# A point-cloud graph stage: the loop over rows written out, and the key comparisons made 32 array rows high and spread

**Trace summary.** How to read it: one execution, slowest core, us unless ns; L and a number is a source line. 1 busy time by engine, 2 the same in 40 slices (tenths; PEclk the granted TensorE clock), 3 DMA queues, 4 the chain that set the end, 5 groups by cost and what they waited for, 6 DMA issues and landing times. The chain is left out here.

```text
span 3578.9 us, 97911 instructions
## 1 busy us (share of the span) xinstructions
PE 2859.4 (80%) x40312; PEld 1706.1 (48%) x40312; DVE 2407.1 (67%) x5131; ACT 1705.4 (48%) x3791; POOL 1636.9 (46%) x2077
## 2 busy tenths in 40 slices
PE   0068987688868989599874797999999999998556
PEld 0034566455644566345653343555555555553343
DVE  6558887588757878487873663777777777762452
ACT  0046666466646666366651343555555555552210
POOL 1038464666539465574640413555565555540000
PEclk6557888688867788777876899999999999999756
DMA  0101111111101111111100301000000000002001
GB/s 25 32 22 43 40 36 28 35 46 37 34 24 42 41 37 35 26 41 38 38 24 32 118 24 50 26 14 27 15 19 23 14 27 15 15 3 94 12 0 31
DMA packets 65746, 114.69 MB, mean 32 GB/s; under 512 B 21163, under 2 KB 29103, under 8 KB 61622
## 3 DMA queue, kind: packets, MB, share of 16 engines
q1 hardware_dynamic: 65270, 108.12, 10.8%
HBM read 50.48 MB, written 6.13 MB: 16 GB/s over the span
## 5 line engine op out<-in xcount | busy, mean ns | idle before, releaser
L698 POOL TENSOR_TENSOR a_x<-a_sorted,a_centre 128x240 f16<-128x240 f32 (+1 forms) x768 | 433.2, 594 | 438.9 <-PE ps L980 405.3
L792 ACT COPY a_values<-ps 128x512 f32<-128x512 f32 (+2 forms) x528 | 283.0, 574 | 260.2 <-PE ps L980 258.2
L472 POOL TENSOR_SCALAR a_perm<-g_targets,a_rank 128x512 bf16<-128x512 f16 x256 | 403.2, 1583 | 0.3
L980 PE MATMUL ps<-a_wnei,a_x 128*32 128x128 f16 (+1 forms) x11008 | 327.4, 273 | 63.6 <-ACT a_values L792 58.8
L1820 POOL TENSOR_SCALAR at_pr<-at_pr,at_sum 128x544 f32<-128x544 f32 x128 | 210.2, 1642 | 334.3 <-DVE at_sum L2019 334.3
L997 PE MATMUL ps<-a_fullT,a_values 128*32 128x32 f32 (+1 forms) x11008 | 297.5, 230 | 67.8 <-DVE a_fullT L1102 64.3
L997 PEld LDWEIGHTS ps<-a_fullT,a_values 128*32 128x32 f32 (+1 forms) x11008 | 275.9, 146 | 126.6 <-DVE a_fullT L1102 73.4
L980 PEld LDWEIGHTS ps<-a_wnei,a_x 128*32 128x32 f16 x11008 | 244.4, 110 | 111.1 <-ACT a_values L792 87.2
L809 ACT ACTIVATE a_full<-a_e,g_own 128x320 f32<-128x320 f32 (+1 forms) x576 | 266.3, 531 | 16.4 <-DVE a_e L1093 14.3
L1080 DVE TENSOR_REDUCE a_e<-ps 128x160 f32<-128x480 f32 (+1 forms) x352 | 211.9, 637 | 79.1 <-PE ps L963 75.8
L1102 DVE STREAM_TRANSPOSE a_fullT<-a_full 128x1024 f32<-128x1024 f32 x192 | 217.8, 1134 | 38.3 <-ACT a_full L809 32.5
(11 more groups left out here) (480 smaller groups left out, 7296.5 us busy)
## 6 DMA issues: line engine op xcount, KB each, us to landing
a_apart<-a_x SPq DMA_DIRECT2D x768, 64.0 KB, 2.0
g_xn<-in_ctxT SPq DMA_DIRECT2D x16, 1024.0 KB, 4.8
pl_wq<-in_wq SPq DMA_DIRECT2D x8, 1024.0 KB, 6.4
po_wo<-in_wo SPq DMA_DIRECT2D x8, 1024.0 KB, 4.8
e_wb<-in_e_wb SPq DMA_DIRECT2D x2, 1024.0 KB
ca_wk<-in_wk SPq DMA_DIRECT2D x1, 2048.0 KB, 12.2
ca_wv<-in_wv SPq DMA_DIRECT2D x1, 2048.0 KB, 16.8
scratch_v_lat<-pl_vout SPq DMA_DIRECT2D x8, 256.0 KB, 2.4
```

Source lines behind the costliest of these rows:

```text
L472: eng.tensor_scalar(w.perm[:, x, m, c, :], g.targets[:, :], w.rank[:, x, i:i + 1], None, ALU.is_equal).then_inc(s.perm, 1)
L698: ins = pool.tensor_tensor(custom(x16, HD * U_MAX * h, [[HD, nu], [KNN, 3], [1, KNN]]), custom(window, F_COLS * h + at, [[3, nu], [1, 3], ...
L792: act.copy(w.values[:, q % 3, us[0] * cols:(us[-1] + 1) * cols], g.ps[:, 4 + i % 2, 0:len(us) * cols]).then_inc(s.vkept, 1)
L980: ins = pe.matmul(g.ps[HD * h:HD * (h + 1), 4 + i % 2, at:at + cols], w.x16[:, q % 2, h, u, :], w.wnei[l][:, part, h, :], start=(part == 0 ...
```

**Starting point.**

- time, median of 3 (lowest to highest): 3575.7 us (3573.66 to 3588.5)
- the profiled execution: time / span: 3581.01 / 3578.9 us
- TensorE / weight loads busy: 2859.4 / 1706.1 us (80% / 48%)
- VectorE / ScalarE / GpSimd busy: 2407.1 / 1705.4 / 1636.9 us
- granted TensorE clock, mean: 0.829 of full speed
- first / second layer of pass 2 (647 to 833, 833 to 1008 us), granted clock: 0.75 / 0.85

**Task.**

```
keys = [_morton_key(q), _morton_key(qt), _hilbert_key(q), _hilbert_key(qt)]
inds = [_window_inds(jnp.argsort(kk, axis=1)) for kk in keys]
...
x16 = allf.reshape(B * N, k, total).astype(jnp.float16).astype(jnp.float32)
qh = x16.reshape(B * N, k, nheads, headdim)
scores = jnp.einsum('bihd,bjhd->bhij', qh, qh) / np.sqrt(headdim)
out = jnp.einsum('bhij,bjhd->bihd', softmax(scores), qh).reshape(B * N, k, total)
h = lrelu(instance_norm(conv(out @ W_lin.T + b_lin))).max(axis=-1)   # layer 1; again for layer 2
return lrelu(instance_norm(conv3([feats, feats1, feats2])))
```

**Modification.** The loop and its register offsets go: one run of 32 rows has all sixteen clouds, in the same order, and one drain. `compares(r)` is false for the first-layer rows of the last four clouds. Each comparison now takes 32 array rows (`HD`) in both matmuls; the rows beyond the digits are zeros, in the table or in the tile. Comparisons come in pairs after the scores, after the values and after the attention of steps 0, 4 and 5. ScalarE copies the gathered and the sorted features after Exp and the squares, where these copies stood ahead of the next step.

```diff
@@ curve_keys (GpSimd; VectorE then waits for 2) and graph_weights (GpSimd)
 pool.memset(flat(tab), 1.0).then_inc(s.ones, 1)
+pool.wait_ge(s.ones, 1)
+pool.memset(tab[:, 4:RK_ROWS, 0:3:2, :], 0.0).then_inc(s.ones, 1)
...
+pool.memset(flat(w.rk), 0.0)
@@ graph_layers
-graph_rows(nc, g, d, w, s, 0, first=True)
-with nc.Fori(0, LAT // NS) as it:
-    graph_rows(nc, g, d, w, s, it)
+graph_rows(nc, g, d, w, s, first=True)
+graph_rows(nc, g, d, w, s)
@@ key_differences
-    for t, rows in ((0, 4), (1, RK_ROWS)):
+    for t, rows in enumerate(spans):      # first_ranks: (4, RK_ROWS); compare: (HD, HD)
@@ graph_rows
-    runs = 2 * NS
+    runs = 2 * LAT
-    rank_at = {0: range(0, 4), 4: range(4, 10), 5: range(10, UNITS)}
+    rank_at = {0: ((0, 1), (2, 3), ()), 4: ((4, 5), (6, 7), (8, 9)), 5: ((10, 11), (12, 13), (14, 15))}
+    def compares(r):
+        return not layer(r) and group(r) + NS < LAT
+    def ranks(r, k, turn):
+        return rank_at[k][turn] if compares(r) and k in rank_at else ()
@@ ScalarE: take_over(q) does the copies of values for step q
+                take_signs(q, 0)
                 for n in range(len(pieces(q))):
                     keep_values(q, n)
-                if not layer(r):
-                    for i in rank_at.get(k, ()):
-                        take_sign(r, i)
-                if k == 2:
-                    keep_raw(r + 1)
-                if k == 3:
-                    keep_sorted(r + 1)
+                take_signs(q, 1)
@@ ScalarE: the loop over steps
                     act.activation(flat(e), flat(e), ACT.Exp, ...)
+                    take_signs(step, 2)
                 square(step - 2)
+                if k == 2 and r + 1 < runs:
+                    keep_raw(r + 1)
+                if k == 3 and r + 1 < runs:
+                    keep_sorted(r + 1)
                 take_over(step + 1)
@@ TensorE: the loop over steps
                     scores(step)
+                    compare_some(r, k, 0)
                     values(step)
-                    if not layer(r):
-                        for i in rank_at.get(k, ()):
-                            compare(r, i)
+                    compare_some(r, k, 1)
                 attention(step - 2)
+                if step < NQ:
+                    compare_some(r, k, 2)
```

More of the change, by code:

```diff
@@ L313, in _ @@
                     link(dve.tensor_scalar(digit[:, i, :], rows[:, half, :], bits, None, ALU.bitwise_and))
-                dve.wait_ge(s.ones, 1)
+                dve.wait_ge(s.ones, 2)
                 link(dve.tensor_scalar(tab[:, 0:2, 0, :], digit[:, 0:2, :], HI_UNIT, None, ALU.mult))
@@ L455, in load_table, with key_differences @@
         sp.dma_start(flat(table[HD * m:HD * m + RK_ROWS]).bitcast(F32),
-                     d.ranktab[bass.ds(b * METHODS + m, 1), :].rearrange("a (k n) -> (a k) n", k=RK_ROWS)).then_inc(sem, 16)
-def key_differences(pe, out, table, i):
+                     d.ranktab[b * METHODS + m:b * METHODS + m + 1, :].rearrange("a (k n) -> (a k) n", k=RK_ROWS)).then_inc(sem, 16)
+def key_differences(pe, out, table, i, spans):
     m, c = i // NCH, i % NCH
-    for t, rows in ((0, 4), (1, RK_ROWS)):
+    for t, rows in enumerate(spans):
         k = slice(HD * m, HD * m + rows)
@@ L508, in _ @@
                             pe.wait_ge(s.signed, old + 1 - sofar[old + 1])
-                    key_differences(pe, g.ps[:, u % banks, :], table[:, x], i).then_inc(s.diffed, 1)
+                    key_differences(pe, g.ps[:, u % banks, :], table[:, x], i, (4, RK_ROWS)).then_inc(s.diffed, 1)
             @block.scalar
@@ L547, in first_ranks, with graph_rows @@
         release(nc, s)
-def graph_rows(nc, g, d, w, s, it, first=False):
-    runs = 2 * NS
+def graph_rows(nc, g, d, w, s, first=False):
+    runs = 2 * LAT
     NQ = runs * NB
@@ L568, in group, with second @@
     def group(r):
-        return r // runs * NS + r % NS
+        return r // (2 * NS) * NS + r % NS
+    def second(n):
+        return n // NS * 2 * NS + NS + n % NS
+    def compares(r):
+        return not layer(r) and group(r) + NS < LAT
+    def ranks(r, k, turn):
+        return rank_at[k][turn] if compares(r) and k in rank_at else ()
     def places(r, k):
-        if r < 2:
-            return [(2 + r, i) for i in range(3 * k, 3 * k + 3 if k < NB - 1 else UNITS)]
         if layer(r):
-            x, half = divmod(r - NS, 2)
-            return [(x, UNITS // 2 * half + i) for i in (range(2 * k, 2 * k + 2) if k < 2 else (k + 2,))]
-        return []
+            n, half = (group(r) // NS + 1) * NS + r % NS // 2, r % 2
+            some = [UNITS // 2 * half + i for i in (range(2 * k, 2 * k + 2) if k < 2 else (k + 2,))]
+        else:
+            n = group(r) + 2 if r % NS < 2 else LAT
+            some = range(3 * k, 3 * k + 3 if k < NB - 1 else UNITS)
+        return [(n, i) for i in some] if n < LAT else []
     def variances(r):
@@ L622, in held @@
     def held(q):
-        return q - NS * NB
+        r, k = divmod(q, NB)
+        return group(r) * NB + k
     def table_sem(x):
@@ L632, in store_rows @@
                 sp.wait_ge(s.out, j + 1)
-                sp.dma_start(d.xatt[bass.ds(it * (NS * TOK) + j * TOK, TOK), :], w.o32[:, :]).then_inc(s.stored, 16)
+                sp.dma_start(d.xatt[j * TOK:(j + 1) * TOK, :], w.o32[:, :]).then_inc(s.stored, 16)
             def load_features(j):
-                tile = 0 if first else (it + j // NT) & (NT - 1)
                 for c in range(NCH):
                     sp.dma_start(w.feat0[C_IN * c:C_IN * (c + 1), j % NS, :],
-                                 g.xn[C_IN * (j % NT):C_IN * (j % NT + 1), bass.ds(tile, 1), P * c:P * (c + 1)]
-                                 .rearrange("p a n -> p (a n)")).then_inc(s.feat, 16)
+                                 g.xn[C_IN * (j % NT):C_IN * (j % NT + 1), j // NT, P * c:P * (c + 1)]).then_inc(s.feat, 16)
             def load_ranks(x):
@@ L646, in load_ranks @@
                     sp.wait_ge(s.diffed, UNITS * (x - 1))
-                load_table(sp, d, w.rk[:, x % 2], (it * NS + NS + x) & (LAT - 1), table_sem(x))
+                load_table(sp, d, w.rk[:, x % 2], NS + x, table_sem(x))
             def set_apart(q):
@@ L671, in _ @@
                 set_apart(step + 2)
[L672 to L679, removed]
+                if k == 3 and r + 1 < runs and compares(r + 1):
+                    load_ranks(group(r + 1))
+                if k == 1 and 2 <= r <= runs and layer(r - 2):
+                    j = group(r - 2)
+                    store_rows(j)
+                    if j + NS < LAT:
+                        load_features(j + NS)
+            store_rows(LAT - 1)
+            sp.wait_ge(s.stored, 16 * LAT)
         @block.gpsimd
@@ L722, in split @@
                 if layer(r):
-                    pool.wait_ge(s.turned, r % NS + 1)
+                    pool.wait_ge(s.turned, group(r) + 1)
                     src = w.fn[:, r % 2]
                 else:
-                    at = ((it * NS + group(r)) & (LAT - 1)) * C_IN
-                    src = g.xnT[:, :, bass.ds(at, C_IN)]
+                    src = g.xnT[:, :, group(r) * C_IN:(group(r) + 1) * C_IN]
                 for p in range(3):
@@ L758, in _ @@
                 if k == 0:
[L759 to L764, removed]
+                    if r + 1 < runs:
+                        split(r + 1)
+                    for n, _ in places(r, k)[:1]:
+                        if n >= NS:
+                            pool.wait_ge(s.gathered, second(n - NS))
+                            pool.wait_ge(s.ranked, UNITS * (n - NS + 1))
+                for n, i in places(r, k):
+                    place(pool, g, w, s, n % NS, i)
         @block.scalar
@@ L801, in take_sign, with take_signs @@
                 act.activation(g.ps[:, 2 + u % 2, :], g.ps[:, 2 + u % 2, :], ACT.Sign,
-                               accum_out=w.rank[:, x, i:i + 1]).then_inc(s.ranked, 1)
+                               accum_out=w.rank[:, x % NS, i:i + 1]).then_inc(s.ranked, 1)
+            def take_signs(q, turn):
+                r, k = divmod(q, NB)
+                for i in ranks(r, k, turn):
+                    take_sign(group(r), i)
             def put_in_place(q):
@@ L828, in take_over @@
                     return
-                r, k = divmod(q, NB)
+                take_signs(q, 0)
                 for n in range(len(pieces(q))):
                     keep_values(q, n)
-                if not layer(r):
-                    for i in rank_at.get(k, ()):
-                        take_sign(r, i)
-                if k == 2:
-                    keep_raw(r + 1)
-                if k == 3:
-                    keep_sorted(r + 1)
+                take_signs(q, 1)
             def normalise_features(r):
@@ L895, in gather_early @@
                 pe.wait_ge(s.parts, made(r))
[L896 to L899, removed]
+                if not layer(r) and group(r) >= 2:
+                    pe.wait_ge(s.perm, UNITS * (group(r) - 1))
```

(34 more changed lines are left out.)

**Forecast.** No engine was taken as full in the graph loop; TensorE came nearest, 37.77 of 43.00 us in a first-layer row, stretched by the clock. Terms 120 + 24 + 48 = 192 us gave 3385 us, range 3330 to 3460.

**Outcome.** Change in run time: -3.0%.

The changed kernel takes 3469.89 us, the median of four runs (3459.02 to 3483.09); the kernel before took 3577.61 us beside it. The ratio is 0.9696 (0.9656 to 0.9736): faster by 108 us, where 192 us were forecast and 3460 us was the top of the range. The profiled execution, the fastest of the four, spans 3457.1 us.

What follows compares the result with a forecast made beforehand.

Steps and rivals of the forecast that it cites:

- The seams: Between passes of the graph loop: each costs 39.9 us, 10.21 us of it waiting for issue; removing three gives 120 us.
- so I count all of it: In the straight run one row's drain lies under the next, so the full 39.9 us per seam is gained.
- The comparisons of the last pass: Last four first-layer rows: dropping 64 unused comparisons brings them to 37 us, 6 us each, 24 us in all.
- The clock in the first layer: Other twelve first-layer rows: paired comparisons of 32 array rows hold the clock, 39 us instead of 43, 48 us; least certain.
- the later ScalarE copies I count as zero: Gathered and sorted feature copies moved later on ScalarE: counted, like the added memsets, as costing zero.
- The way to the other side: Four times the code in line: TensorE waits 10.21 us for issue in each of 32 rows, 327 us, about 3710 us; slower 0.04.

**Why the forecast had the side right and the size wrong.**

**The main cause.** The gain is the straight run's: the four passes of the loop written out as one, so that the drain and restart between passes go. Written out alone, without the comparisons of the last pass, the kernel took 3455.07 us against 3585.95 us for the kernel before, 131 us. In its trace the fifteen second-layer rows, which held the three seams between passes, fell by 120 us, the four rows that lost their comparisons by 16 us, and the other twelve first-layer rows rose by 11 us. The whole change gained less, 108 us, since the later ScalarE copies of the gathered and sorted features gave some back and the comparisons over 32 array rows, most of them zeros, brought nothing. Two faults make up most of the miss: with the copies early again and comparisons over all 128 array rows, in a kernel that ranks by the sum of the four keys, the time was 0.9469 of the time before, 3388 us on 3577.61 us. The forecast had said 3385 us (192 us off the 3575.7 us that it had is 3384). That the two agree so closely is in part luck: by the traces the second layer gave 127 us there instead of 120, the last four first-layer rows 15 instead of 24, and the other twelve 43 instead of 48.

**The seams: right.** The prediction counted 39.9 us for each of three seams, 120 us. With the straight run alone the fifteen second-layer intervals went from 867.09 to 746.72 us, 120 us. TensorE's idle time in them fell from 176.9 to 92.1 us, 31.1 us of it the waits for issue at the loop's head, and its busy time from 690.2 to 654.6 us. The step "so I count all of it" was a little too bold: the drain work of a group now lies in the first-layer rows behind it, and the twelve such rows with comparisons rose from 522.79 to 533.74 us, 11 us. That this rise is the drain's is argued: in the second and third group the first row behind the turn grew most, from 44.60 to 49.14 and from 45.49 to 49.84 us.

**The comparisons of the last pass: right in kind, too large.** The forecast was 24 us for four rows. They fell from 176.70 to 160.49 us, 16 us. In the first two of them GpSimd still made 16 permutation matrices each and was busy 43.04 and 41.38 us; they took 43.69 and 41.94 us, the other two 38.36 and 36.50, near the forecast's 37.

**The clock in the first layer: wrong, and the larger part of the miss.** The step that failed is that comparisons of 32 array rows, in pairs between other matmuls, would hold the clock, for 48 us. The forecast had named the chance that this term is near nothing, and so it is: the twelve rows went from 522.79 to 524.90 us, their mean granted clock from 0.75 to 0.77, and putting the comparisons back to 4 and 6 array rows gave a ratio of 0.9690 beside 0.9696. (Against the straight run alone, where these rows took 533.74 us, the whole rest of the change is worth 9 us in them.) The diagnosis behind the step was right in the main, that the half clock follows the comparisons and costs about this much; that 32 rows would mend it was wrong. With the comparisons over all 128 rows, same number, order and columns, a comparison matmul fell from 518 to 396 ns, the clock of the twelve rows rose to 0.96, their time fell from 524.90 to 474.87 us, 50 us, and the ratio from 0.9696 to 0.9531. The Trainium skill, page "TensorE: Matmul & The Clock Gate", section "Part 1: The HAM clock gate", names two states, 1.2 and 2.4 GHz, and lets recent busy-ness of TensorE decide. The trace agrees on the two levels (0.61 and 0.39 us for the same mask matmul). The time in which TensorE is busy does not tell the two versions apart: in the third row of the second four clouds it was busy 39.53 of 42.57 us with comparisons of 32 rows, at a clock of 0.74, and 30.46 of 35.94 us with 128, at 1.00.

**GpSimd was left out.** The forecast called TensorE the engine nearest to full and set all twelve rows at 39 us, near VectorE. In the first two rows of each four, GpSimd makes 16 permutation matrices, 25.1 us, and is busy about 42 us whatever the clock does: its 42.15 of 43.00 us stood in the row that the forecast quoted and was not used. With comparisons over 128 rows these six rows took 254.79 us, 42.5 each, at a clock of 0.93, and the other six 220.08 us, 36.7 each, at 0.99. The mean, 39.6, is near the forecast's 39, by a bound too high in one half and too low in the other: that is luck. That GpSimd sets the 42.5 us is read from its busy time; no run took work off it.

**The later copies: counted as zero, cost 22 to 31 us.** The step that failed is "the later ScalarE copies I count as zero". Putting the two copies back to their early place changed the ratio from 0.9696 to 0.9609, 31 us, and with comparisons over 128 rows from 0.9531 to 0.9469, 22 us; given the intervals these are one size. The second-layer rows fell from 765.64 to 742.06 us. Later, the copies stand just ahead of the copies of the values that TensorE waits for. Over the fifteen second-layer rows these waits come to 66.4 us with the later copies and 60.7 us with the early ones, the longest 2.8 and 2.2 us; TensorE's busy time is 666.4 and 649.8 us, its granted clock 0.84 and 0.86. So 7.0 us of the 23.6 are idle time and 16.6 us busy time. How the loss divides between wait and clock is not settled: between the version with later copies and 4 and 6 array rows and the straight run alone, which differ in how the comparisons are spread too, 12.0 us of 17.9 are idle time. That the longer pause is what lowers the clock was not tried by itself.

**Code in line: no cost seen.** The way to the other side, a wait for issue in every row, did not come; the wait of 10.21 us at the loop's head went with the loop, and no wait for issue in the graph stage is longer than 1.7 us.

**What to carry to other kernels.**

Before an operand is padded with zeros to hold the clock, time one version at the array's full height: 32 rows did nothing here, and 128 rows gave 50 us in twelve rows at no instruction more. That version ranked by the sum of the keys; one with the right order at 128 rows was not tried. Price each row by the engine that is fullest in that row, GpSimd too, before a term for the clock is written down. A copy moved later on one engine can cost by TensorE's clock as well as by its own wait, so look at busy time and granted clock, not only at the waits.

**What the runs showed that was not expected.**

A comparison doesn't need full rows to go with the full clock. In the version with 128 rows each of the four tables fills at most six of its 32 rows with digits and ones, so at least 104 of the 128 rows are zeros, and the clock held all the same: 1.00 in the row of 35.94 us. With 32 rows, at least 26 of them zeros, it was 0.74 in the same row. Whether the number of rows alone makes the difference, or also the at most 24 filled rows in place of 6, is not shown.

Leaving comparisons out did not give the clock that comparisons over 128 rows did: the last four first-layer rows, which have none, had a mean granted clock of 0.82 in the changed kernel, the twelve with 128 rows 0.96. TensorE was idle 52 of 160 us in the former and 89 of 475 us in the latter.

Less TensorE time in one layer did not raise the clock in the next: with 128 rows the second-layer rows took 771.52 us at a clock of 0.83, with 32 rows 765.64 us at 0.84, although the first layer had shed 50 us.
